# Value products of a decoder layer as three fp32r products on split probabilities and values

### Which function is being tuned?

```python
x, ctx_4096: (16, 256, 2048) float32
# _L0_attn_ref: 4 heads of 512 columns; q_bind, k_bind, v_bind are vectors of 512 per head
B, T, D = x.shape
H, HD = (N_HEADS, HEAD_DIM)
scale = HD ** (-0.5)
xh = x.reshape(B, T, H, HD)
Q = xh * q_bind
K = xh * k_bind
V = xh * v_bind
scores = jnp.einsum('bthd,bshd->bhts', Q, K) * scale
causal = jnp.tril(jnp.ones((T, T), dtype=bool))
attn = jnp.where(causal, jax.nn.sigmoid(scores * 4.0), 0.0)
out = jnp.einsum('bhts,bshd->bthd', attn, V)
...
x = _layernorm(x + _L0_attn_ref(...))
x = _layernorm(x + _L0_xattn_ref(...))
x = _layernorm(x + _L0_ffn_ref(...))
```

### Which lines change?

The three products of a head become nine: `av` calls `three` on a high and a low fp32r part of the probabilities and of the values. VectorE makes both parts of the probabilities (a copy and a subtraction of 384 columns), ScalarE makes the high part of the values (a copy of 1024 columns) and GpSimd the low part (two subtractions of 512 columns). `prob` and `xv` and the new parts have one buffer each, where `prob` and `xv` had two, so the parts of a head wait for the value products of the head before, and tanh for the split of the probabilities before. The scores stay in plain fp32.

```diff
--- before.py
+++ after.py
@@ -137,13 +137,15 @@
         raw = sb("raw", [P, 2, 1024])
         xt_buf = sb("xt_buf", [P, 2, DT_, T])
         xd = sb("xd", [P, 2, DT_, T])
-        prob = sb("prob", [P, 2, 3, P])
+        prob = sb("prob", [P, 3, P])
+        prob_part = sb("prob_part", [P, 2, 3, P], F32R)
+        xn_part = sb("xn_part", [P, 2, CT_, HD], F32R)
         c_part = sb("c_part", [P, 2, CT_, D], F32R)
         ct_part = sb("ct_part", [P, NT_, 2, T], F32R)
         e_buf = sb("e_buf", [P, D])
         t_part = sb("t_part", [P, 2, 2, 512], F32R)
         m_part = sb("m_part", [P, OT_, 2, T], F32R)
-        xv = sb("xv", [P, 2, CT_, HD])
+        xv = sb("xv", [P, CT_, HD])
         ybuf = sb("ybuf", [P, 4, T])
         gs = sb("gs", [P, T])
         gt = sb("gt", [P, CT_, P])
@@ -208,7 +210,8 @@
         stored = sem("stored")
         xt_loaded = [sem(f"xt_loaded{k}") for k in range(2)]
         xd_made = sem("xd_made")
-        prob_ready = sem("prob_ready")
+        prob_step, prob_ready = sem("prob_step"), sem("prob_ready")
+        xn_hi, xn_lo = sem("xn_hi"), sem("xn_lo")
         c_hi, c_lo = sem("c_hi"), sem("c_lo")
         ct_hi, ct_lo = sem("ct_hi"), sem("ct_lo")
         kmax_step, kmax_ready = sem("kmax_step"), sem("kmax_ready")
@@ -369,12 +372,12 @@
 
             def av(i, h):
                 pe.wait_ge(prob_ready, i * H + h + 1)
-                pe.wait_ge(xv_made, (i * H + h) * 2 + 2)
+                pe.wait_ge(xn_lo, (i * H + h) * 2 + 2)
                 for t in range(CT_):
                     free(i, "av", h, t)
                     for s in range(t + 1):
-                        last = mm(bank("av", h, t)[:, :], prob[:, h % 2, s + t, :], xv[:, h % 2, s, :],
-                                  start=s == 0, stop=s == t)
+                        last = three(bank("av", h, t)[:, :], lambda p: prob_part[:, p, s + t, :],
+                                     lambda p: xn_part[:, p, s, :], s == 0, s == t)
                     last.then_inc(bank_full[bank_of("av", h, t)], 1)
 
             def kproj(i, h, between=()):
@@ -654,7 +657,9 @@
 
             def tanh(i, h):
                 act.wait_ge(*full(i, "qk", h))
-                activation(prob[:, h % 2, :, :].rearrange("p a t -> p (a t)"), bank("qk", h)[:, 0:3 * P], ACT.Tanh,
+                if not (isinstance(i, int) and i == 0 and h == 0):
+                    act.wait_ge(prob_ready, i * H + h)
+                activation(prob[:].rearrange("p a t -> p (a t)"), bank("qk", h)[:, 0:3 * P], ACT.Tanh,
                            scale=2.0 * HD ** -0.5).then_inc(bank_free[bank_of("qk", h)], 1)
 
             def c_split_hi(i, c):
@@ -713,6 +718,12 @@
             def m_hi_part(i, h):
                 act.wait_ge(*freed(i, "mt", h, 2))
                 activation(m_part[:, h, HI, :], msum, ACT.Copy).then_inc(m_hi, 1)
+
+            def xv_split_hi(i, h):
+                act.wait_ge(xv_made, (i * H + h) * 2 + 2)
+                if h > 0:
+                    act.wait_ge(*full(i, "av", h - 1, 1))
+                activation(xn_part[:, HI, :, :], xv[:], ACT.Copy).then_inc(xn_hi, 1)
 
             def mid_copies(i):
                 act.wait_ge(*full(i, "mid"))
@@ -754,7 +765,7 @@
             def linear(i, nxt):
                 ahead = {6: lambda: c_split_hi(nxt, 0),
                          9: lambda: c_split_hi(nxt, 1), 13: lambda: c_split_hi(nxt, 2),
-                         18: lambda: c_split_hi(nxt, 3)}
+                         18: lambda: c_split_hi(nxt, 3), 19: lambda: xv_split_hi(nxt, 0)}
                 for s in range(3, NT_ + 5):
                     n = s - 3
                     if 0 <= n < NT_:
@@ -813,6 +824,7 @@
                 et_hi_parts(i, 0, 3)
                 if ffn:
                     gates_exp(i)
+                xv_split_hi(i, 1)
                 g_scale(i, 0)
                 gt_copy(i, 0)
                 m_hi_part(i, 0)
@@ -822,11 +834,13 @@
                 et_hi_parts(i, 1, 0)
                 exp_keys(i, 1, [3])
                 et_hi_parts(i, 1, 1)
+                xv_split_hi(i, 2)
                 tanh(i, 2)
                 et_hi_parts(i, 1, 2)
                 et_hi_parts(i, 1, 3)
                 g_scale(i, 1)
                 tanh(i, 3)
+                xv_split_hi(i, 3)
                 gt_copy(i, 1)
                 m_hi_part(i, 1)
                 exp_keys(i, 2, [0, 1, 2])
@@ -856,6 +870,7 @@
             def first():
                 for c in range(CH):
                     c_split_hi(0, c)
+                xv_split_hi(0, 0)
                 tanh(0, 0)
 
             def rest(i):
@@ -922,11 +937,18 @@
             def xv_make(i, h, tiles=range(CT_)):
                 if 0 in tiles:
                     pool.wait_ge(x_loaded[h], i * 16 + 16)
-                    if h >= 2:
-                        pool.wait_ge(*full(i, "av", h - 2, 1))
+                    if not (isinstance(i, int) and i == 0 and h == 0):
+                        pool.wait_ge(xn_lo, (i * H + h) * 2)
                 cols = slice(h * HD, (h + 1) * HD)
                 for t in tiles:
-                    tt(xv[:, h % 2, t, :], xa[:, t, cols], vb[:, cols], ALU.mult).then_inc(xv_made, 1)
+                    tt(xv[:, t, :], xa[:, t, cols], vb[:, cols], ALU.mult).then_inc(xv_made, 1)
+
+            def xv_split_lo(i, h, tiles=range(CT_)):
+                if 0 in tiles:
+                    pool.wait_ge(xn_hi, i * H + h + 1)
+                for t in tiles:
+                    tt(xn_part[:, LO, t, :], xv[:, t, :], xn_part[:, HI, t, :].bitcast(F32),
+                       ALU.subtract).then_inc(xn_lo, 1)
 
             def x1_split_lo(i, c):
                 pool.wait_ge(x1_hi, i * CH + c + 1)
@@ -956,7 +978,7 @@
                          10: lambda: c_split_lo(nxt, 1, [0]), 11: lambda: c_split_lo(nxt, 1, [1]),
                          13: lambda: c_split_lo(nxt, 2, [0]), 14: lambda: c_split_lo(nxt, 2, [1]),
                          15: lambda: xv_make(nxt, 0, [0]), 16: lambda: xv_make(nxt, 0, [1]),
-                         20: lambda: c_split_lo(nxt, 3)}
+                         20: lambda: (c_split_lo(nxt, 3), xv_split_lo(nxt, 0))}
                 for s in range(3, NT_ + 5):
                     q, a = divmod(s - 6, 2)
                     if a == 0 and 0 <= q < NT_ // 2:
@@ -976,8 +998,10 @@
                 xv_make(i, 1)
                 for c in range(1, CH):
                     ct_split_lo(i, c)
+                xv_split_lo(i, 1)
                 for h in (2, 3):
                     xv_make(i, h)
+                    xv_split_lo(i, h)
                 if ffn:
                     root(i - 1, 2)
                 root(i, 0)
@@ -997,6 +1021,7 @@
                     if c == 2:
                         pool.wait_ge(vb_ready, 1)
                         xv_make(0, 0)
+                xv_split_lo(0, 0)
 
             def rest(i):
                 root(i - 1, 1)
@@ -1084,8 +1109,15 @@
 
             def probs(i, h):
                 dve.wait_ge(*freed(i, "qk", h))
-                v.scalar_tensor_tensor(prob[:, h % 2, :, :], prob[:, h % 2, :, :], 1.0, halfmask[:], ALU.add,
-                                       ALU.mult).then_inc(prob_ready, 1)
+                v.scalar_tensor_tensor(prob[:], prob[:], 1.0, halfmask[:], ALU.add,
+                                       ALU.mult).then_inc(prob_step, 1)
+                dve.wait_ge(prob_step, i * 2 * H + 2 * h + 1)
+                if h > 0:
+                    dve.wait_ge(*full(i, "av", h - 1, 1))
+                v.tensor_copy(prob_part[:, HI, :, :], prob[:]).then_inc(prob_step, 1)
+                dve.wait_ge(prob_step, i * 2 * H + 2 * h + 2)
+                v.tensor_tensor(prob_part[:, LO, :, :], prob[:], prob_part[:, HI, :, :].bitcast(F32),
+                                ALU.subtract).then_inc(prob_ready, 1)
 
             def x2t_lo_parts(i, j):
                 dve.wait_ge(x2t_hi, (i - 1) * 8 + j + 1)
```

### Where does the old version spend its time?

The page is one execution under the profiler, slowest core; times in us unless marked ns, Lnnn a source line. Parts: engine busy times, 40 slices in busy tenths (PEclk is TensorE's granted clock), DMA queues, the critical chain, the costliest instruction groups (busy, mean ns, idle before and its releaser), DMA issues.

```text
span 2636.2 us, 50347 instructions
## 1 busy us (share of the span) xinstructions
PE 2444.9 (93%) x15300; PEld 2094.0 (79%) x15300; DVE 2009.7 (76%) x4446; ACT 1423.7 (54%) x4722; POOL 1090.3 (41%) x865
## 2 busy tenths in 40 slices
PE   4999999999999999999999999999999999999996
PEld 3887887878878787787878878788787887878785
DVE  6687877777787877877878787777878778778775
ACT  2373754737457383663736547374473735638363
POOL 4161542625336163452625426253362534526241
PEclk7999999999999999999999999999999999999997
DMA  5120211202112121121202212021120211211000
GB/s 194 41 81 17 89 73 65 89 25 78 69 65 89 46 76 49 65 97 65 78 21 81 81 65 89 15 83 73 65 89 37 77 57 65 89 73 63 35 34 33
DMA packets 51404, 176.33 MB, mean 67 GB/s; under 512 B 5024, under 2 KB 5152, under 8 KB 46752
## 3 DMA queue, kind: packets, MB, share of 16 engines
q1 hardware_dynamic: 51104, 172.70, 17.3%
HBM read 139.13 MB, written 33.55 MB: 66 GB/s over the span
## 4 chain that ended last, share of the span: by engine, by line
PE 63%; DVE 17%; ACT 9%; issue 8%; POOL 1%; DMA 0%; ACTq 0%; DVEq 0%; SPq 0%; POOLq 0%
PE bank L354 14%; PE bank L356 13%; PE bank L355 13%; PE bank L365 6%; PE bank L376 6%; PE bank L398 3%; ACT e_buf L746 3%; PE bank L492 2%; PE bank L518 2%; DVE xa L1188 2%; PE bank L548 2%; DVE e_buf L1265 1%; DVE qmin L1256 1%; DVE t_part L1138 1%; DVE xd L1081 1%
## 5 line engine op out<-in xcount | busy, mean ns | idle before, releaser
L746 ACT ACTIVATE e_buf<-bank,qmin 128x64 f32<-128x64 f32 x1024 | 311.7, 333 | 159.8 <-DVE e_buf L1265 159.6
L354 PE MATMUL bank<-ct_part,t_part 128*128 128x256 f32 x1024 | 315.8, 308 | 40.2 <-DVE t_part L1138 39.1
L354 PE MATMUL bank<-m_part,t_part 128*128 128x256 f32 x1024 | 313.3, 306 | 31.9 <-DVE t_part L1315 31.2
L944 POOL TENSOR_TENSOR e_buf<-e_buf,qrden 128x512 f32<-128x512 f32 x256 | 270.4, 1059 | 127.2 <-DVE qrden L1280 120.1
L698 ACT ACTIVATE t_part<-bank 128x512 fp32r<-128x512 f32 x256 | 149.8, 599 | 302.5 <-PE bank L356 281.5
L355 PE MATMUL bank<-ct_part,t_part 128*128 128x256 f32 x1024 | 295.2, 288 | 0.0
L356 PE MATMUL bank<-ct_part,t_part 128*128 128x256 f32 x1024 | 294.8, 288 | 0.0
L356 PE MATMUL bank<-m_part,t_part 128*128 128x256 f32 x1024 | 288.9, 282 | 0.0
L355 PE MATMUL bank<-m_part,t_part 128*128 128x256 f32 x1024 | 288.8, 282 | 0.0
L1138 DVE TENSOR_TENSOR t_part<-bank,t_part 128x512 fp32r<-128x512 f32 x256 | 173.3, 689 | 135.0 <-ACT t_part L698 133.7
L939 POOL TENSOR_TENSOR rstd<-ve,minus_half 128x2 f32<-128x2 f32 x48 | 33.1, 690 | 572.6 <-DVE ve L1179 572.6
(11 more groups left out here) (153 smaller groups left out, 7238.9 us busy)
## 6 DMA issues: line engine op xcount, KB each, us to landing
xt_buf<-in_xt SPq DMA_DIRECT2D x64, 512.0 KB, 4.7
raw<-in_ctx SPq DMA_DIRECT2D x64, 512.0 KB, 5.8
xa<-in_x SPq DMA_DIRECT2D x64, 512.0 KB, 3.9
raw<-in_ctxt SPq DMA_DIRECT2D x64, 512.0 KB, 3.8
out<-x SPq DMA_DIRECT2D x32, 1024.0 KB, 4.0
vb<-in_bv_v SPq DMA_DIRECT2D x1, 1024.0 KB, 8.0
x<-in_bt SPq DMA_DIRECT2D x1, 1024.0 KB, 8.8
x<-in_art SPq DMA_DIRECT2D x1, 544.0 KB, 8.6
```

Of the source, the lines that this page charges most:

```text
L354: mm(dst, stat(HI), mov(HI), start=first, stop=False)
L746: one = activation(e_buf[:, o + h * LD:o + (h + 1) * LD], bank("q", s)[:, h * LD:(h + 1) * LD], ACT.Exp, bias=qmin[:, s % 2, h:h + 1], sca ...
L944: tt(v, v, qrden[:, n % 2, :].unsqueeze(2).to_broadcast([P, LH, LD]), ALU.mult).then_inc(q_norm, 1)
```

### What were the times without the change?

| what | value |
|---|---|
| time, median of 3 runs | 2640.33 us (2638.0 to 2640.78) |
| the profiled execution's own time | 2637.93 us |
| span of the profiled execution | 2636.2 us |
| TensorE matmuls busy | 2444.9 us, 93% |
| TensorE weight loads busy | 2094.0 us, 79% |
| VectorE busy | 2009.7 us, 76% |
| ScalarE busy | 1423.7 us, 54% |
| GpSimd busy | 1090.3 us, 41% |
| mean granted TensorE clock | 0.98 |
| chain that ended last | TensorE 63%, VectorE 17%, ScalarE 9%, issue 8%, GpSimd 1% |
| value products (L376), share of the chain in the round from 1160 to 1330 us | 7.6% |

### Did it help?

Run time went up by 5.9%.

The changed kernel takes 2794.21 us (2793.42 to 2795.22, 4 runs) where the kernel before took 2639.16 us beside it: a ratio of 1.0588 with a 95% interval of 1.0574 to 1.0602, 155 us more. The profiled execution has a span of 2793.3 us.

The account below looks back on a forecast made before the run. TensorE, busy for 93% of the span, was taken as the bound. Per round 1.5 us won stood against 1.8 us lost at worst, perhaps 1.3; over 16 rounds net -3 to +5 us, so 2638 us, between 2614 and 2660.

Parts of the forecast that it names:

- Nine fp32r products take 2.07 us where three fp32 products take 2.58, so 32 us are saved on TensorE.: Value products on TensorE: nine at 0.23 us replace three fp32 ones, about 0.5 us saved per head, 32 us over 64 heads.
- the saving of head 3: Head 3's share of the product saving, expected to be lost because a layernorm stretch bounded by VectorE follows it.
- VectorE's two operations are about 0.8 us per head with their waits.: Probability split on VectorE: copy about 0.26 us, subtraction 0.46 us, 0.8 us with two waits, 51 us in all.
- a small surcharge: Head 0, probabilities: a step took 1.27 us while GpSimd was busy, so the two new operations may cost over 1 us.
- Head 1 costs 0.8 us.: Head 1: the split stands in a full VectorE run ahead of the key minima and mask that TensorE needs; 0.8 us.
- For heads 2 and 3 VectorE has room.: Probability splits of heads 2 and 3: VectorE was expected to have room for the two new operations.
- GpSimd's added work could slow VectorE by 1 us more per round, and the kernel takes 2658 us.: GpSimd's added 10 us per round slow VectorE's SBUF operations where they meet; slower by over 0.2% had chance 0.34.
- the strongest way to be slower: GpSimd's added work slowing VectorE's operations on SBUF data, 1 us more per round, kernel about 2658 us.
- the likeliest case: Whole kernel: no change, net between -3 and +5 us over 16 rounds, 2638 us; within 0.2% had chance 0.24.
- The rivals: Explanations tested against the collision theory: amount of VectorE's own new work; single buffers and the added ScalarE copy; no chances given.

### Why was the prediction wrong?

The main cause of the 155 us: the change puts two new VectorE operations on data in SBUF and two new GpSimd operations per head into the same crowded stretches, and there each GpSimd operation holds up VectorE's next operation that has two inputs in SBUF, or is a copy or a scaling there, until it ends. TensorE waits for VectorE behind them, and behind the long waits it runs for a while at half clock. VectorE's copy and subtraction went from 408 and 558 ns, without GpSimd's new operations, to 847 and 1037 ns with them. With both kinds of split left out (the low parts zero, all nine products kept) the kernel took 2630.51 us; with the probability split put back alone 2666.49; with the GpSimd low part put back alone 2691.8; with both 2794.21. So 36 and 61 us come from each alone and 66 us only from the two together. Of these 66 us, 38 are in the time that TensorE is busy with the same matmuls, at a lower granted clock, and 29 in its waits.

Point by point:

- "Nine fp32r products take 2.07 us where three fp32 products take 2.58, so 32 us are saved on TensorE." The saving is real and was a little oversized: one set took 2.15 us in the changed kernel, so 64 sets save 27.5 us. With the low parts left out and ScalarE's copy for head 1 moved ahead of the gates the kernel took 2600.18 us, 37.2 us less than the kernel before. TensorE's waits were the same there (171.2 against 172.1 us) and its busy time 38.9 us less, so nothing shows that the saving of head 3, which the forecast wrote off, was lost in that kernel. The 11 us of busy time beyond the products' own saving go with a higher granted clock, 0.987 against 0.981. In the changed kernel the saving is spent.
- "VectorE's two operations are about 0.8 us per head with their waits." This is the term that was mis-sized. Undisturbed they do take about that, 0.36 and 0.56 us, and the mean without GpSimd's low part was 408 and 558 ns. In the changed kernel the means were 847 and 1037 ns. I had a row with the collision in it (the probability multiply of head 0 took 1.27 us, against 0.55 elsewhere), and used it as a small surcharge, not as the rule for each such operation that follows it. The kernel before had a second sign of it, an operation of 8 columns that took 924 ns. In head 0 the three operations in a row took 4.1 us, and TensorE's wait behind them went from 0.2 to 43.5 us in all.
- "Head 1 costs 0.8 us." It cost 3.9 us of waiting a round: TensorE's wait for the mask went from 6.9 to 69.3 us in all. Only 0.9 us of this is the split. The larger part is the gate operations (VectorE scales the experts' middle result by the gates, four operations of 64 columns a round), which the change does not touch and which the forecast left out: as the values now have one buffer, GpSimd's multiply of head 2 can start only behind the copy of head 1, and so it and the new subtractions run beside the gates. Those operations of 64 columns went from 219 to 976 ns each. When only the copy was moved forward, with the low parts left out, they went from 461 to 219 ns and the kernel was 30.3 us faster with the same work; TensorE's waits were 16.6 us less and its busy time 14.8 us.
- "For heads 2 and 3 VectorE has room." It was wrong for head 2: the copy and the subtraction took 1.33 and 1.53 us beside GpSimd's multiply of head 3, and TensorE waited 1.46 us for the key split behind them, 30 us more in all than before.
- "GpSimd's added work could slow VectorE by 1 us more per round, and the kernel takes 2658 us." I named the right mechanism as the strongest way to be slower, but priced it at 20 us over the likeliest case, where the kernel came out 155 us slower. (1 us in each of 16 rounds is 16 us over 2638, so the sum gives 2654 and not 2658; it changes nothing here.) A GpSimd operation of 512 columns lasts about 1.3 us. VectorE's operations with two SBUF inputs, its copy and its scaled queries were held to the end of the one that they met: 0.9 to 1.5 us each, for operations of 8 to 384 columns. Operations with one input in SBUF were not: a reciprocal took 0.17 us, a scaling of one column 0.15 us and the layernorm statistics 0.64 us each beside GpSimd. The price goes by the number of operations of the first kind that meet, not by their columns.
- The clock was in no term. TensorE's busy time in the changed kernel is 49.6 us longer than in the one without the low parts (2470.4 against 2420.8 us) for the same 15492 matmuls, with a mean granted clock of 0.962 against 0.981. Behind the waits of 4.6 and 2.9 us, each of which comes 15 times, its clock stood at 0.56 and 0.57 over some 3.5 us, the lower of its two levels for most of it. By estimate that is 0.44 x 3.5 = 1.54 us lost at each, 46 us in all. With the probability split alone the wait for the mask was 2.5 us and had such a fall behind it in 9 of 15 rounds, with the GpSimd low part alone it was 3.6 us and had one in all 15, with neither it was 1.5 us and had none: that is the clock's part in why the two together cost more than their sum. Against the kernel before, waits of 129 us and busy time of 25 us (the saving of the products is already in it) make up 154 of the 157 us between the spans.

The rivals: VectorE's own work is a true part, 36 us, but not the main one. Single buffers and ScalarE's copy as such cost nothing that shows, since the kernel with both of them, the low parts left out and the copy moved forward took 2600.18 us; the single buffer matters through when GpSimd starts. Moving GpSimd's subtraction later, with all work kept, brought only 16 us, because the next VectorE operations (the scaled queries) were held up then: four of them took 4.3 us, not 1.1. Moving the copy earlier brought 24 us. In both the collisions in head 0 and head 2 were left as they were. Whether an order exists in which all the splits fit without a loss was not tried. The kernels with a low part left out multiply zeros in its place; whether that bears on the clock was not tested by itself.

The Trainium skill, page "SBUF — State Buffer", section "Who interferes with whom", states that VectorE and GpSimd share a pair of SBUF ports as an exclusive lock, held for the whole instruction: a VectorE operation with two SBUF inputs beside a GpSimd operation that reads SBUF, or a copy, cast or `tensor_scalar` in a two-port mode, blocks or is blocked, whichever comes second, and other operations with at most one SBUF input do not contend. The traces agree: the gates' operations of 64 columns, with two SBUF inputs, took 976 ns on average where most of them ran beside GpSimd and 219 ns without it, GpSimd's two multiplies took 3.04 us where VectorE's operation had come first, and neither the statistics on SBUF data (680 ns) nor the reductions that read PSUM (683 to 686 ns) changed between the kernels. The same page, section "Summary: rules for kernel authors", advises to schedule whichever of the two is off the critical path; here VectorE's side was on it.

### What carries over to other kernels?

Before an elementwise step is given to GpSimd, list VectorE's operations with two SBUF inputs, and its wide copies and scalings in SBUF, that will run beside it, and price each at the length of the GpSimd operation rather than at its own; a chain of small operations is the worst neighbour. What a product scheme saves on TensorE, here 0.4 us a head, can be lost several times over where its operands are prepared. Look at two sources of waiting together and do not only add them up: here the longer waits had a lower clock behind them more often. When a buffer is made single, look at what can now start later, and beside what: one copy placed earlier was worth 24 us here with all the work kept, and 30 us with the low parts left out.

### What was not expected of the hardware?

- The length of TensorE's wait did not by itself tell whether the granted clock fell behind it. Waits of 1.3 to 1.7 us inside a round had no full fall behind them. All 15 waits of 4.6 us, all 15 of 2.9 us and all 15 of 2.5 us in the changed kernel had one, to 0.56 to 0.61 over some 3.5 us. The same wait of 2.5 us ahead of the turned keys had one in 13 of 15 rounds of the kernel before, and in 4 of 15 when the low parts were left out and the copy moved forward. What decides it is not shown.
- A VectorE operation of 8 columns (`gdif`) took 0.92 us beside a GpSimd operation and 0.17 us without.
- GpSimd is held up as well, when VectorE's operation comes first: its two multiplies of 512 columns took 3.04 us in head 2, where VectorE's multiply had begun 0.02 us earlier, and 2.52 us in head 1.
